# Inverse square roots of a transformer block: GpSimd's power instruction, or Newton steps on VectorE

## The edit

GpSimd's powers go. VectorE computes each inverse root by an integer first guess and three Newton steps, in a chain of small instructions. The values under the root (`n1x`) and the intermediate (`n1t`) lie in spare columns of bank `O`, and the iterate (`ny`) in SBUF. The chain for heads and tokens runs in slots 0, 4, 8 and 12 at point 6, between the reciprocal and the scaling of `O`; that of the second layernorm is spread over points 1 to 7 of slot 3, in bank `ACC`. `hn` has two buffers. Standardising by both layernorms, the square of the modulated tokens, and the copies of `modA`, `modC` and `rV` move from VectorE to ScalarE, standardising as scale and bias, with the bias from VectorE. In the first batch's lead, projections use bank `M6` where they used `O`.

```diff
-        hn = sb("hn", [P, NW + 2 * NT])
+        hn = sb("hn", [P, 2, NW + NT])
+        ny = sb("ny", [P, NW + NT])
...
+        AT = NT * (DH + 1) + 4
+        n1x, n1t, floor, n1m = (O[:, AT + at:AT + at + n] for at, n in
+                                ((0, NW + NT), (NW + NT, NW + NT), (2 * (NW + NT), NW), (3 * NW + 2 * NT, NT)))
...
-            return (O, ACC) if isinstance(b, int) and b < 0 else (M6, M6)
+            return (M6, ACC) if isinstance(b, int) and b < 0 else (M6, M6)
...
             @block.gpsimd
...
-                        nc.gpsimd.tensor_tensor(v, v, hn[:, t * 2 * GH:(t + 1) * 2 * GH].unsqueeze(2)
+                        nc.gpsimd.tensor_tensor(v, v, hn[:, par, t * 2 * GH:(t + 1) * 2 * GH].unsqueeze(2)
...
-                    powers(b, h)
-
-                def powers(b, h):
-
-                    norms = h % GH == 0 and live(b, h, 8)
-                    tokens = h in (0, 4) and batch(b + 1)
-                    if norms or tokens:
-                        cols = slice(0 if norms else NW, NW + NT if tokens else NW)
-                        hold(pool, nx_rdy, GROUPS * b + GROUPS + h // GH + 1)
-                        nc.gpsimd.tensor_tensor(hn[:, cols], nx[:, cols], half[:, cols], ALU.pow).then_inc(hn_rdy, 1)
-                    if h == 3 and batch(b - 1):
-                        pool.wait_ge(n2_rdy, b)
-                        nc.gpsimd.tensor_tensor(hn[:, NW + NT:], nx[:, NW + NT:], half[:, NW + NT:],
-                                                ALU.pow).then_inc(n2_pow, 1)
...
             @block.scalar
...
+                    if h == 1 and batch(b + 1):
+                        nc.scalar.activation(modA[:], modT[:, :, bass.ds(b + 1, 1)].rearrange("p j b -> p (j b)"),
+                                             ACT.Copy).then_inc(modA_rdy, 1)
+                        act.wait_ge(nb1_rdy, b + 2)
+                        for t in range(NT):
+                            nc.scalar.activation(xh[:, t, :], x_in[:, t, :], ACT.Identity, scale=hn[:, 0, NW + t:NW + t + 1],
+                                                 bias=nb1[:, t:t + 1]).then_inc(xh_rdy, 1)
+                    if h == 2 and batch(b + 1):
+                        act.wait_ge(aux_rdy, b + 2)
+                        nc.scalar.activation(sqT[:], M7[:], ACT.Square, scale=modA[:, 1:2],
+                                             bias=modA[:, 0:1]).then_inc(sq_rdy, 1)
...
+                    if h == 4 and batch(c):
+                        act.wait_ge(nb2_rdy, b)
+                        for t in range(NT):
+                            nc.scalar.activation(xh[:, t, :], x1[:, t, :], ACT.Identity, scale=rs2[:, t:t + 1],
+                                                 bias=nb2[:, t:t + 1]).then_inc(x1_rdy, 1)
...
             @block.vector
...
-                def standardize(src, cols, t, ready):
-                    V.tensor_scalar(xh[:, t, :], src[:, t, :], mv[:, t, 0:1], hn[:, cols][:, t:t + 1],
-                                    ALU.subtract, ALU.mult).then_inc(ready, 1)
+                def newton(X, T, Y, steps):
+                    for k in steps:
+                        v = settled()
+                        if k == 0:
+                            done(v.tensor_single_scalar(T.bitcast(I32), X.bitcast(I32), 1, ALU.arith_shift_right))
+                        elif k == 1:
+                            done(v.tensor_scalar(Y.bitcast(I32), T.bitcast(I32), -1.0, MAGIC, ALU.mult, ALU.add))
+                        elif k % 3 == 2:
+                            done(v.tensor_tensor(T, Y, X, ALU.mult))
+                        elif k % 3 == 0:
+                            done(v.scalar_tensor_tensor(T, T, -0.5, Y, ALU.mult, ALU.mult))
+                        else:
+                            done(v.scalar_tensor_tensor(Y, T, 1.5, Y, ALU.add, ALU.mult))
+
+                def inverse_roots(b, h):
+                    norms = h % GH == 0 and live(b, h, 8)
+                    tokens = h in (0, 4) and batch(b + 1)
+                    if not norms and not tokens:
+                        return
+                    par = ((h + 8) // GH) % 2
+                    cols = slice(0 if norms else NW, NW + NT if tokens else NW)
+                    X, T, Y = n1x[:, cols], n1t[:, cols], ny[:, cols]
...
+                    if norms:
+                        dve.wait_ge(ss_rdy, HEADS * b + h + 8 + GH)
+                        done(settled().tensor_tensor(n1x[:, 0:NW].rearrange("p (t n) -> p t n", n=2 * GH), ss[:, par],
+                                                     floor.rearrange("p (t n) -> p t n", n=2 * GH), ALU.max))
+                    newton(X, T, Y, range(10))
+                    if live(b, h, 3):
+                        dve.wait_ge(qn_d, HEADS * b + h + 4)
+                    settled().scalar_tensor_tensor(hn[:, par, cols], T, 1.5, Y, ALU.add, ALU.mult).then_inc(hn_rdy, 1)
+                    if tokens and h == 0:
+                        hold(dve, hn_rdy, GROUPS * b + GROUPS + 1)
+                        V.tensor_tensor(nb1[:], hn[:, par, NW:], n1m, ALU.mult).then_inc(nb1_rdy, 1)
...
                 def between(b, h, p):
...
-                    if (norms or tokens) and p == 1:
...
+                    if p == 6:
+                        if h == 4 and batch(b + 1):
+                            dve.wait_ge(ms_rdy, b + 2)
+                        inverse_roots(b, h)
...
                 def behind(b, h, p):
...
+                        newton(n2x, n2t, ny[:, 0:NT], ((), (0, 1), (2, 3), (4,), (5, 6), (7, 8), (), (9,))[p])
                         if p == 7:
-                            dve.wait_ge(n2_pow, b)
-                            for t in range(NT):
-                                standardize(x1, LN2, t, x1_rdy)
+                            done(settled().scalar_tensor_tensor(rs2[:], n2t, 1.5, ny[:, 0:NT], ALU.add, ALU.mult))
+                            settled().tensor_tensor(nb2[:], rs2[:], n2m, ALU.mult).then_inc(nb2_rdy, 1)
```

More of the change, by code:

```diff
@@ L62 @@
 FFN0 = 7
-VEC_STEPS = 86
+VEC_STEPS = 142
 MAGIC = 1597463007.0
@@ L112, in block_kernel @@
         aux = sb("aux", [P, SEQ])
-        hn = sb("hn", [P, NW + 2 * NT])
-        half = sb("half", [P, NW + 2 * NT])
+        hn = sb("hn", [P, 2, NW + NT])
+        ny = sb("ny", [P, NW + NT])
+        nb1, nb2, rs2 = sb("nb1", [P, NT]), sb("nb2", [P, NT]), sb("rs2", [P, NT])
         rV = sb("rV", [P, NT])
-        clamp = sb("clamp", [P, NT])
-        nx = sb("nx", [P, NW + 2 * NT])
+        ms = sb("ms", [P, NT])
         ss = sb("ss", [P, 2, NT, 2 * GH])
@@ L176, in quiet @@
             return ACC[:, at:at + n].rearrange("p (t e) -> p t e", e=shape[1])
-        n2x, n2t = ACC[:, 0:NT], ACC[:, NT:2 * NT]
+        n2x, n2t, n2m = (ACC[:, NT * i:NT * (i + 1)] for i in range(3))
+        AT = NT * (DH + 1) + 4
+        n1x, n1t, floor, n1m = (O[:, AT + at:AT + at + n] for at, n in
+                                ((0, NW + NT), (NW + NT, NW + NT), (2 * (NW + NT), NW), (3 * NW + 2 * NT, NT)))
         sco_p, scb_p, gs_p, eq_p = quiet(0, NT, E), quiet(64, NT, E), quiet(128, NT, NG), quiet(144, NT * NG, NG)
@@ L214, in _ @@
                 pool.memset(ones[:], 1.0).then_inc(built, 1)
-                pool.memset(half[:], -0.5).then_inc(built, 1)
                 pool.memset(seg[:], 1.0).then_inc(built, 1)
@@ L218, in _ @@
                 pool.memset(Vh[:, :, :, DH:DH + 1], 1.0).then_inc(built, 1)
-                pool.wait_ge(built, 8)
+                pool.wait_ge(built, 7)
                 pool.memset(seg[:, :, 0:1], 0.0).then_inc(built, 1)
@@ L224, in _ @@
                 pool.memset(spread0, 0.0).then_inc(built, 1)
-                pool.wait_ge(built, 11)
+                pool.wait_ge(built, 10)
                 for r in range(2):
@@ L230, in _ @@
                                        channel_multiplier=1).then_inc(built, 1)
-                    pool.wait_ge(built, 12 + r)
+                    pool.wait_ge(built, 11 + r)
                 pool.affine_select(out=lt[:], in_=lt[:], compare_op=ALU.is_ge, fill=0.0,
@@ L244, in done @@
                     dve.wait_ge(vec0, n[0])
-                dve.wait_ge(built, 14)
+                dve.wait_ge(built, 13)
                 done(nc.vector.tensor_copy(ident16[:], ident[:]))
@@ L290, in block_kernel @@
         ms_rdy = sem("ms_rdy")
-        nx_rdy, n2_rdy, n2_pow = sem("nx_rdy"), sem("n2_rdy"), sem("n2_pow")
+        nb1_rdy, nb2_rdy = sem("nb1_rdy"), sem("nb2_rdy")
+        modA_rdy, modC_rdy, aux_rdy = sem("modA_rdy"), sem("modC_rdy"), sem("aux_rdy")
         rV_rdy = sem("rV_rdy")
@@ L528, in slot @@
                     exponential(b, h, 1)
+                    if h == 1 and batch(b + 1):
[9 more added lines that the diff above has]
+                                             bias=modA[:, 0:1]).then_inc(sq_rdy, 1)
+                    if h == 2 and batch(c):
+                        if batch(b - 2):
+                            act.wait_ge(yT_rdy, b - 1)
```

(66 more changed lines are left out.)

## What the kernel has to compute

```python
mod = (_silu(c) @ wmod).reshape(8, 6, 1, 128)           # sa, ca, ga, sb, cb, gb
h = _layernorm(x) * (1 + ca) + sa                        # (x - mean) / sqrt(var + 1e-5)
# attention(h):
x_ = h * rsqrt(mean(h**2) + eps) * norm_w
q, k, v = x_ @ Wq, *split(x_ @ Wkv)
q = q / maximum(norm(q), 1e-12) * (gamma_q + 1) * 8      # per head; k alike
attn = softmax(tanh(q @ k.T / 50) * 50 / 8)
x = x + ga * ((attn @ v) @ Wo)
h = _layernorm(x) * (1 + cb) + sb
x = x + gb * moe(h)                                      # 4 of 16 experts, and a shared one
```

## Where the time went without the edit

| | |
|---|---|
| time, median of 3 runs | 1425.99 us (1424.76 to 1426.65) |
| profiled execution: its own time | 1424.32 us |
| its span in the trace | 1422.2 us |
| mean granted clock of TensorE | 0.867 |
| GpSimd busy | 1233.5 us, 87% of the span |
| TensorE busy | 1033.3 us, 73% |
| VectorE busy | 943.4 us, 66% |
| ScalarE busy | 734.5 us, 52% |

### Profiler output for the unedited kernel

How to read it: one execution, slowest core, us unless ns; L and a number is a source line. 1 busy time by engine, 2 the same in 40 slices (tenths; PEclk the granted TensorE clock), 3 DMA queues, 4 the chain that set the end, 5 groups by cost and what they waited for, 6 DMA issues and landing times. The chain is left out here.

```text
span 1422.2 us, 26739 instructions
## 1 busy us (share of the span) xinstructions
PE 1033.3 (73%) x9638; PEld 711.7 (50%) x9638; DVE 943.4 (66%) x1623; ACT 734.5 (52%) x1044; POOL 1233.5 (87%) x817
## 2 busy tenths in 40 slices
PE   3566656778876778777778688776977578787867
PEld 2334444556544555545545455444654456555544
DVE  4655556676766765866677766767766666577646
ACT  1356664655535564645555555455654455645621
POOL 3999999999989999999999999999998999998210
PEclk9978898888987897968899788978888789988988
DMA  4223232212221121312114121212212112123000
GB/s 165 45 60 45 45 46 38 60 31 38 45 60 38 38 45 25 68 38 42 34 30 84 23 45 38 58 42 45 38 30 53 38 38 46 31 64 47 10 16 8
DMA packets 154815, 63.70 MB, mean 45 GB/s; under 512 B 137280, under 2 KB 149568, under 8 KB 154560
## 3 DMA queue, kind: packets, MB, share of 16 engines
q1 hardware_dynamic: 154688, 61.98, 21.8%
HBM read 9.52 MB, written 2.10 MB: 8 GB/s over the span
## 5 line engine op out<-in xcount | busy, mean ns | idle before, releaser
L1015 DVE TENSOR_TENSOR pl<-pr,ph 128x2048 f16<-128x2048 f32 x128 | 351.7, 2748 | 43.3 <-POOL ph L457 43.3
L457 POOL TENSOR_SCALAR ph<-pr 128x2048 f16<-128x2048 f32 x128 | 244.8, 1913 | 53.9 <-ACT pr L522 53.8
L513 ACT ACTIVATE pr<-S 128x1024 f32<-128x1024 f32 x256 | 260.9, 1022 | 9.7 <-DVE pl L1015 9.2
L522 ACT ACTIVATE pr<-pr 128x1024 f32<-128x1024 f32 x256 | 262.8, 1056 | 0.0
L655 PE MATMUL O<-Vh,ph 128*128 128x65 f16 x2048 | 226.3, 204 | 22.3 <-DVE O_sb L1028 22.3
L640 PE MATMUL S<-QK 128*128 128x512 f16 x512 | 220.6, 431 | 15.0 <-issue 10.8
L497 POOL TENSOR_TENSOR hn<-nx,half 128x32 f32<-128x32 f32 (+2 forms) x34 | 219.0, 6441 | 11.5 <-DVEq L1101 11.4
L656 PE MATMUL O<-Vl,ph 128*128 128x64 f16 x2048 | 225.7, 202 | 0.0
L657 PE MATMUL O<-Vh,pl 128*128 128x65 f16 x2048 | 225.7, 203 | 0.0
L655 PEld LDWEIGHTS O<-Vh,ph 128*128 128x128 f16 x2048 | 201.7, 104 | 28.2 <-DVE pl L1015 24.9
L641 PE MATMUL S<-QK,KS 128*128 128x512 f16 x512 | 215.3, 421 | 0.0
(11 more groups left out here) (194 smaller groups left out, 2177.3 us busy)
## 6 DMA issues: line engine op xcount, KB each, us to landing
KS<-QK SPq DMA_DIRECT2D x64, 256.0 KB, 3.7
x_in<-in_x SPq DMA_DIRECT2D x8, 256.0 KB, 3.1
QK<-qks SPq DMA_TRANSPOSE x128, 3.1
x<-in_x SPq DMA_DIRECT2D x8, 256.0 KB, 3.3
out<-hb SPq DMA_DIRECT2D x8, 256.0 KB, 2.4
pr<-in_wqkv SPq DMA_DIRECT2D x1, 1536.0 KB, 8.9
OT<-in_wg SPq DMA_DIRECT2D x1, 576.0 KB, 11.5
OT<-in_wu SPq DMA_DIRECT2D x1, 576.0 KB, 12.4
```

The costliest lines, as they stand in the source:

```text
L457: nc.gpsimd.tensor_scalar(ph[:, h % 2].rearrange("p a q -> p (a q)"), pr[:, h % 2].rearrange("p a q -> p (a q)"), 1.0, 0.0, ALU.mult, ALU. ...
L513: nc.scalar.activation(pr[:, k, 2 * u:2 * u + 2, :], S[u][:], ACT.Tanh, scale=QSCALE * QSCALE / SOFTCLAMP).then_inc(tanh_d, 1)
L522: nc.scalar.activation(half, half, ACT.Exp, scale=SOFTCLAMP * DH ** -0.5).then_inc(exp_d, 1)
L1015: V.tensor_tensor(pl[:, h % 2], pr[:, h % 2], ph[:, h % 2], ALU.subtract).then_inc(plo_rdy, 1)
```

## Forecast, written ahead of the run

GpSimd was taken to bound the kernel; losing 229 us of powers alone gives 1197 us, but with TensorE level, 13% off roughly 1290 us saves 170 us: 1255 us, 8 times in 10 between 1210 and 1305.

## Timing with the edit

New time over old: 0.9141, so faster.

The changed kernel takes 1302.82 us (median of 4 runs, 1300.37 to 1305.15), the kernel before 1425.38 us (median of 4): a ratio of 0.9141, 95% interval 0.9121 to 0.9161, or 123 us less. The profiled execution has a span of 1298.6 us, and a mean granted clock of TensorE of 0.919 where it was 0.867.

A forecast was written before the change was run, and what follows sets the result against it.

The forecast's parts named there:

- GpSimd bounds the stretch: Where the change acts, GpSimd is busiest: 375 of 400 us and 276 of 290 us in the steady batches.
- The time would end at 1255 us and not at 1197 us: Steady batches: GpSimd falls to about 530 us of 690, level with TensorE's 522, VectorE about 480; 170 us saved, not 229.
- the sum: Whole kernel: 13% less over the roughly 1290 us in which GpSimd is nearly full, 170 us, giving 1255 us.
- an allowance for waits: Steady batches: engines tied by waits in every head, so the busiest is at 88 to 90% of the time, not 94%.
- Part of TensorE's busy time is at the low clock and could shrink: Steady batches: TensorE's granted clock was 0.83 and 0.87, so its busy time could shrink with fewer gaps; no size given.
- VectorE ends about where it was: VectorE: chains add about 100 us; standardising (some 62 us), the square and small copies leave it.
- ScalarE gains 60 to 80 us and keeps slack: ScalarE: work moved off VectorE adds some 60 to 80 us of busy time, and slack remains.
- The strongest way to the other side: Between reciprocal and scaling of O: chain delays next PV and hn, 6.4 us in each of 34 groups; about 1450 us; slower 0.04.

## Review

### Why the prediction was right, and where it was mis-sized

The main cause of the measured outcome: GpSimd bounded nearly every head, and its power instructions lay on the path almost whole. With each power replaced by a multiply and nothing else changed, the kernel took 1252.8 us, 173 us less than before. What replaced the powers gives 50 us of that back, so that 123 us remain: a chain in VectorE's queue and new work in ScalarE's queue made GpSimd wait. With the chains shortened to one Newton step and the first layernorm's standardising back on VectorE the kernel took 1247.2 us, 56 us less than as changed.

- *GpSimd bounds the stretch.* Right. A slot (one head of a batch) with a power took some 14 us on GpSimd and takes 8.5 to 9.2 us without, like most others.
- *The time would end at 1255 us and not at 1197 us, because TensorE and VectorE come level with GpSimd and its busy share drops from 94 to 88 to 90%.* The measured 1302.8 us lies at the upper edge of the range of 1210 to 1305 us. On GpSimd the forecast comes to 229 us less work and 59 us more idle time (229 - 170). Measured were 207 us less work (1233.5 to 1026.3 us) and 84 us more idle time (188.7 to 272.3 us): 22 us off in the one and 25 us in the other, which is the missing 48 us but for rounding and profile against median. The step that failed is the reason for the idle time. With multiplies for the powers it rose by only 8 us (to 196.7), the time fell by the 170 us that were forecast, and GpSimd stayed 93% busy (371.6 of 400 us), so TensorE's like busy time was no second bound. The waits came instead from the new work in the queues of VectorE and ScalarE, for which the sum had nothing. That GpSimd's share came out as forecast (88% from 600 to 1170 us), and the time inside the range, is luck: an allowance for waits that didn't come about covered most of those that did.
- *Part of TensorE's busy time is at the low clock and could shrink.* It went from 1033.3 to 989.4 us, with a mean granted clock of 0.919 where it was 0.867.
- *VectorE ends about where it was.* Right as a sum: 943.4 to 920.0 us, with chain instructions of 190 to 200 ns where 170 to 228 were taken. But it was the wrong question. The 34 chains for heads and tokens stand each in one piece of 2.7 to 3.1 us in VectorE's queue, and what lies behind them is awaited. In a batch around 630 us of the trace the chain of slot 12 holds up VectorE's gate of the feed-forward part, TensorE stands 2.9 us for that gate, then runs 7 us at a mean granted clock of 0.58 where it had 1.00, and GpSimd waits 4.8 us for exp. With one Newton step in place of three (1.4 us less a chain, 34 x 1.4 = 48 us) the kernel took 1260.2 us, 43 us less; with that in slots 8 and 12 only, 1282.2 us, 21 us less.
- *ScalarE gains 60 to 80 us and keeps slack.* Right that it keeps slack (59% busy), too high in the gain: 33 us, since standardising a tile took 482 ns there and 1132 or 895 ns on VectorE. But wrong in order: in slot 1 ScalarE stood 4.1 us for the chain's result before it could standardise. Emptying the next projection, whose matmuls had ended at 673.6 us, came behind that at 677.2 us, and tanh and exp behind it. With the first layernorm's standardising back on VectorE the kernel took 1277.6 us, 25 us less. With one step as well it took 1247.2 us, and GpSimd's idle time was 206.2 us, 18 us above the kernel before and not 84.
- *The strongest way to the other side: the chain holds up the next head's PV and `hn`.* The place was right, the channel mostly wrong. PV's waits for the scaling of O fell from 22.3 to 8.3 us, about as without powers and without chains (8.8 us). GpSimd's waits for `hn` came to 11.5 us, 4.9 us of them in the lead; in the slot 0 at 672 us of the trace GpSimd waited 1.8 us for `hn` and later 1.9 us for exp all the same. In the steady batches the chain's harm went through the gate and through ScalarE.
- *The lead.* Not in the sum: GpSimd's first `ph` starts at 86.2 us where it was 79.4 us. One Newton step brings it to 81.9 us, so the chains make most of that, by GpSimd's waits for `hn`; the rest, perhaps the projections' move to another bank, was not tried by itself.

The powers were 229 us of GpSimd's time, and its busy time fell by 207. In nearly every head one of its instructions runs about 2 us long while VectorE computes `pl`, from two SBUF tiles: here the square of query and key, once with `pl` running and once without, from the changed kernel's timeline:

```profile
648.57 2.93 DVE L1073 TENSOR_TENSOR pl<-pr,ph 128x2048 f16<-128x2048 f32 x1
649.31 3.09 POOL L449 TENSOR_TENSOR sq<-qk 128x512 f32<-128x512 f32 x1
...
667.52 1.04 POOL L449 TENSOR_TENSOR sq<-qk 128x512 f32<-128x512 f32 x1 [0.28 <-ACT qk L560]
```

Where a power used to take this delay, another instruction takes it now: the square's mean rose from 1304 to 1668 ns, and the six kinds of instructions that GpSimd runs in nearly every head took 1012.2 us together where they took 992.7. The Trainium skill says on its page "GPSIMD Engine Reference", section "Specifications", that GpSimd shares its SBUF interfaces with VectorE, with contention when a VectorE instruction has two SBUF inputs. The trace agrees: 3.09 us against 1.04. The maximum on 32 columns, which now begins the chain, fits this too: with both inputs in SBUF it took 191 to 1817 ns (mean 729, median 216), and with one in PSUM it takes 185 to 197 ns.

Still open is whether the chains could stand behind the scaling of O at less cost; no other place was tried.

### What to carry to other kernels

To price the removal of work from a bounding engine, put a cheap instruction in its place and time that; here it gave 173 us, and the 50 us by which the real change fell short are then the least that the replacement cost; the cheap instructions still took some 35 us of GpSimd's time, so the whole price is higher. Moving work to engines with slack is judged by queue order, not by busy sums: ask what stands behind the new instruction in its engine's queue, and who waits for that. A chain of dependent small instructions in one piece delays whatever is queued behind it by its whole length (here 43 us came back of 48 us that the chains were shortened by), and a gap that it opens on TensorE can be followed, as in the batch shown, by a stretch at a lower clock.

### What was not expected of the hardware

GpSimd's power grew with its columns: 1.03 us for 4, 5.43 us for 32 and 6.13 us for 36 in the shortest calls, (6.13 - 5.43) / 4 = 0.175 us a column, where a multiply of the same tiles has a median of 0.26 us. And an idle gap of 2.9 us on TensorE was followed by some 7 us in which score matmuls were 0.44 us apart rather than 0.23, at a mean granted clock of 0.58, before the clock was 1.00 again.
